# A graph network's last gather adds to rows of x in SBUF instead of filling buffers that VectorE adds

**Profiler page.** The page is one execution under the profiler, slowest core; times in us unless marked ns, Lnnn a source line. Parts: engine busy times, 40 slices in busy tenths (PEclk is TensorE's granted clock), DMA queues, the critical chain, the costliest instruction groups (busy, mean ns, idle before and its releaser), DMA issues.

```text
span 2527.2 us, 36666 instructions
## 1 busy us (share of the span) xinstructions
PE 1990.0 (79%) x8910; PEld 1516.7 (60%) x8910; DVE 1666.9 (66%) x7418; ACT 1286.8 (51%) x3671; POOL 1900.4 (75%) x1969
## 2 busy tenths in 40 slices
PE   3999104999999938874899958979888888888886
PEld 1222103777777726754778846767766766676675
DVE  5999314777777725533566647867777777777774
ACT  0000333677777724432445537767666666666662
POOL 7777776777777777777777777777777777777775
PEclk9999555555555555555555558999999999999998
DMA  6422994555444445899977765443434344444320
GB/s 136 127 54 56 361 390 116 146 151 149 140 140 140 142 122 93 136 138 98 109 130 136 116 125 109 107 104 94 116 82 115 82 115 86 112 97 108 79 35 15
DMA packets 234288, 310.23 MB, mean 123 GB/s; under 512 B 118646, under 2 KB 161821, under 8 KB 234076
## 3 DMA queue, kind: packets, MB, share of 16 engines
q1 hardware_dynamic: 134144, 194.46, 23.4%
q0 software_dynamic: 62720, 61.82, 23.1%
q10 hardware_dynamic: 37212, 51.61, 6.0%
HBM read 194.23 MB, written 116.23 MB: 123 GB/s over the span
## 4 chain that ended last, share of the span: by engine, by line
POOL 38%; PE 18%; issue 14%; DMA 12%; DVE 10%; ACT 4%; SPq 2%; ACTq 1%; POOLq 1%; DVEq 0%
POOL out_dram L542 13%; POOL Y L538 13%; PE ps L627 12%; POOL XS L538 10%; DMA kp<-masks_d 6%; DVE hot_hi L1021 5%; PE ps L710 3%; DVE hot_lo L1020 2%; POOL xdrow L538 2%; ACT h L865 2%; DMA XS<-xaug_d,src_i 1%; DMA xl<-in_x_dram 1%; PE ps L712 1%; ACTq L843 1%; ACT xa L826 1%
## 5 line engine op out<-in xcount | busy, mean ns | idle before, releaser
L542 POOL DMA_INDIRECT out_dram<-xdrow,sidx_i x392 | 387.5, 989 | 127.3 <-issue 117.0
L538 POOL DMA_INDIRECT Y<-hop,slots_i x392 | 382.6, 976 | 119.4 <-issue 118.8
L538 POOL DMA_INDIRECT XS<-xaug_d,src_i x392 | 374.3, 955 | 125.8 <-issue 122.1
L538 POOL DMA_INDIRECT XS<-hop,slots_i x392 | 374.9, 956 | 123.5 <-issue 115.7
L538 POOL DMA_INDIRECT xdrow<-in_x_dram,dst_i x360 | 348.2, 967 | 109.7 <-issue 109.1
L627 PE MATMUL ps<-w,S 65*128 65x64 f32 x1568 | 383.0, 426 | 48.7 <-DVE S L1195 48.7
L627 PEld LDWEIGHTS ps<-w,S 65*128 65x128 f32 x1568 | 385.0, 330 | 50.8 <-DVE S L1195 50.7
L1195 DVE TENSOR_TENSOR_SCAN S<-kp,S,ps 64x512 f32<-64x512 bf16 x194 | 244.7, 1261 | 218.3 <-PE ps L712 129.0
L865 ACT ACTIVATE h<-XD,shift,rstd 128x64 f32<-128x64 f32 x784 | 278.7, 428 | 0.0
L627 PE MATMUL ps<-f_xn,r 128*128 128x192 f32 x784 | 259.1, 412 | 4.0 <-DVE t L1297 3.3
L627 PE MATMUL ps<-w_pair,dT 128*128 128x128 f32 x784 | 239.5, 461 | 0.0
(11 more groups left out here) (227 smaller groups left out, 4067.6 us busy)
## 6 DMA issues: line engine op xcount, KB each, us to landing
xaug_d<-xa ACTq DMA_DIRECT2D x48, 520.0 KB, 11.3
XD<-in_x_dram SPq DMA_DIRECT2D x48, 512.0 KB, 5.3
hop<-zb SPq DMA_DIRECT2D x48, 512.0 KB, 3.5
out_dram<-XD SPq DMA_DIRECT2D x48, 512.0 KB, 5.6
masks<-masks_d SPq DMA_DIRECT2D x24, 1024.0 KB, 6.6
xl<-in_x_dram ACTq DMA_DIRECT2D x36, 512.0 KB, 10.1
xsrc_d<-XS SPq DMA_DIRECT2D x24, 520.0 KB, 5.0
XSb<-xsrc_d SPq DMA_DIRECT2D x24, 520.0 KB
```

Source lines behind the costliest of these rows:

```text
L538: pool.indirect_dma_start(dest, None, table, bass.IndirectOffsetOnAxis(ap=index.bitcast(U32), axis=0)).then_inc(done, 16)
L542: pool.indirect_dma_start(table, bass.IndirectOffsetOnAxis(ap=index.bitcast(U32), axis=0), source, None, bounds_check=N - 1, oob_is_err=Fa ...
```

**Starting point.**

- median of 3 runs: 2528.85 us
- profiled execution: its own time, its span: 2529.16 us, 2527.2 us
- TensorE (matmuls) busy: 1990.0 us (79%)
- GpSimd busy: 1900.4 us (75%)
- VectorE busy: 1666.9 us (66%)
- ScalarE busy: 1286.8 us (51%)
- packets of the GpSimd queue, share of 16 DMA engines: 62720 packets, 61.82 MB, 23.1%

**Task.**

```python
h = relu(layernorm(x))
x = x + gcn(relu(gcn(h, W1, b1)), W2, b2)       # gcn: x @ W, segment_sum over edges, + b
h = relu(layernorm(x))
x = x + pna(h, edge_attr)                        # per edge: [h[dst], h[src], edge_attr @ W_e + b_e] @ W_pre + b_pre,
                                                 # then mean, min, max, std over dst, three scalings, W_post, W_lin
```

**Patch.** The third stage's gather goes into `XSb`, on top of the loaded x rows, with `compute_op=ALU.add`; the 12 buffers `Y` and VectorE's addition are gone, and `x2` holds the destinations' half alone. VectorE's statistics and ScalarE's normalization read the sources' half from `XSb`. A gather waits for its batch's load of `XSb` and no longer for a free `Y`, and a load waits for the normalization (`h_ready3`), not for the addition (`summed`), three batches back. The semaphores of the second stage's gathers count on for the adding ones.

```diff
--- before.py
+++ after.py
@@ -35,7 +35,7 @@
 AFTER = (EB - 4, EB - 3)
 STARTING = EB - 2
 TURN = (*range(EARLY), *BETWEEN, *AFTER, STARTING)
-XS_N, XD_N, XB_N, Y_N, X2_N, R2_N, O_N = 3, 4, 3, 12, 7, 6, 8
+XS_N, XD_N, XB_N, X2_N, R2_N, O_N = 3, 4, 3, 7, 6, 8
 SCATTER = 9
 assert N == (NB - 1) * ROWS + NTAIL * BT and E == (G - 1) * GROUP + ETAIL * TILES
 STEPS = 2 * G
@@ -47,6 +47,11 @@
 
     at = TURN.index(n)
     return sum(groups_in(TURN[t]) * TILES for t in range(at % 3, at, 3))
+
+
+def all_sources(k, q):
+
+    return TILES * sum(groups_in(bq % EB) > q for bq in range(k, 2 * EB, XS_N))
 
 
 def groups_in(batch):
@@ -192,7 +197,7 @@
 
 
         a2 = Room(nc, shared, END)
-        x2 = [a2(f"x2_{n}", [P, 2 * TILES, D]) for n in range(X2_N)]
+        x2 = [a2(f"x2_{n}", [P, TILES, D]) for n in range(X2_N)]
         parts3 = [a2(f"parts3_{n}", [P, 2 * TILES, 6]) for n in range(2)]
         mv3 = [a2(f"mv3_{n}", [P, 2 * TILES, 2]) for n in range(2)]
         std3, rstd3, shift3 = ([a2(f"{t}3_{n}", [P, 2 * TILES]) for n in range(2)] for t in ("std", "rstd", "shift"))
@@ -214,7 +219,6 @@
         XSb = [a3(f"XSb{n}", [P, BT, W]) for n in range(XB_N)]
         XDb = [a3(f"XDb{n}", [P, BT, D]) for n in range(XB_N)]
         HB = [a3(f"HB{n}", [P, BT, D]) for n in range(XB_N)]
-        Y = [a3(f"Y{n}", [P, TILES, D]) for n in range(Y_N)]
         cat = [a3(f"cat{n}", [P, BT, 2 * D]) for n in range(2)]
         masks = [a3(f"masks{n}", [P, 2, ROWS], BF16) for n in range(2)]
 
@@ -266,7 +270,8 @@
         s_deg, s_degT = sem("degree_rows"), sem("degree_rows_turned")
         s_done0 = sem("first_stage_done")
 
-        xs_gathered = [sems(f"xs_gathered{n}", BATCH) for n in range(XS_N)]
+        xs_gathered = [sems(f"xs_gathered_hop2_added{n}", BATCH) for n in range(XS_N)]
+        hop2_added = xs_gathered
         xs_stored, xd_loaded, out_stored1 = sems("xs_stored", XS_N), sems("node_rows_loaded", XD_N), sems(
             "node_rows_stored", XD_N)
         kp_loaded, hop_stored = sems("keep_loaded", 2), sems("hop_stored", 2)
@@ -276,9 +281,9 @@
             sem(t) for t in ("transposed", "dT_ready", "scanned", "hop_product", "dense_product",
                              "hop_ready", "dense_ready"))
 
-        xb_loaded, ec_loaded, mk_loaded = sems("batch_loaded", XB_N), sems("edge_attr_loaded", 2), sems(
-            "masks_loaded", 2)
-        hop2_gathered, out_stored3 = sems("hop2_gathered", Y_N), sems("out_stored", O_N)
+        sb_loaded, xb_loaded, ec_loaded, mk_loaded = sems("sources_loaded", XB_N), sems("ends_loaded", XB_N), sems(
+            "edge_attr_loaded", 2), sems("masks_loaded", 2)
+        out_stored3 = sems("out_stored", O_N)
         summed, halves_ready3, moments_ready3, std_ready3, inverted3, recips3, h_ready3 = (sem(t + "_3") for t in (
             "summed", "halves_ready", "moments_ready", "std_ready", "inverted", "recips", "h_ready"))
         catT_done, hdT_done, catT_ready, hdT_ready, msg_done, ext_done, sums_in, sums_scanned, extremes_scanned = (
@@ -430,8 +435,8 @@
 
                 k, m = b % XB_N, groups_in(b) * TILES
                 if b >= XB_N:
-                    hold(summed, BATCH * (b - XB_N + 1))
-                sp.dma_start(flat(XSb[k][:, 0:m, :]), xsrc_d[b * P:(b + 1) * P, 0:m * W]).then_inc(xb_loaded[k], 16)
+                    hold(h_ready3, BATCH * (b - XB_N + 1))
+                sp.dma_start(flat(XSb[k][:, 0:m, :]), xsrc_d[b * P:(b + 1) * P, 0:m * W]).then_inc(sb_loaded[k], 16)
                 sp.dma_start(flat(XDb[k][:, 0:m, :]), xdst_d[b * P:(b + 1) * P, 0:m * D]).then_inc(xb_loaded[k], 16)
 
             def load_own3(b):
@@ -595,11 +600,15 @@
                 pool.wait_ge(hop_stored[n], 16 * EB)
 
             def own(g):
-                if g >= Y_N:
-                    pool.wait_ge(summed, g - Y_N + 1)
+
+                b, q = divmod(g, BATCH)
+                pool.wait_ge(sb_loaded[b % XB_N], 16 * (b // XB_N + 1))
                 settle(pool)
                 for k in range(TILES):
-                    gather(Y[g % Y_N][:, k, :], hop2, slots_i[:, g, k:k + 1], hop2_gathered[g % Y_N])
+                    index = slots_i[:, g, k:k + 1]
+                    pool.indirect_dma_start(XSb[b % XB_N][:, q * TILES + k, 0:D], None, hop2,
+                                            bass.IndirectOffsetOnAxis(ap=index.bitcast(U32), axis=0),
+                                            compute_op=ALU.add).then_inc(hop2_added[b % XB_N][q], 16)
 
             def results(g):
                 pool.wait_ge(out_ready, g + 1)
@@ -902,7 +911,8 @@
                 need(act, hdT_done, i - 1)
                 for t in range(2 * TILES):
                     to = cat[b % 2][:, q * TILES + t, 0:D] if t < TILES else hd[i % 2][:, t - TILES, :]
-                    ins = A(to, x2[i % X2_N][:, t, :], ACT.Relu, bias=shift3[i % 2][:, t:t + 1],
+                    rows = XSb[b % XB_N][:, q * TILES + t, 0:D] if t < TILES else x2[i % X2_N][:, t - TILES, :]
+                    ins = A(to, rows, ACT.Relu, bias=shift3[i % 2][:, t:t + 1],
                             scale=rstd3[i % 2][:, t:t + 1])
                 ins.then_inc(h_ready3, 1)
 
@@ -1229,16 +1239,18 @@
             def both_ends(i):
                 b, q = divmod(i, BATCH)
                 part = slice(q * TILES, (q + 1) * TILES)
-                dve.wait_ge(xb_loaded[b % XB_N], 48 * (b // XB_N + 1))
-                V.tensor_tensor(x2[i % X2_N][:, TILES:, :], XDb[b % XB_N][:, part, :], HB[b % XB_N][:, part, :], ALU.add)
-                dve.wait_ge(hop2_gathered[i % Y_N], 64 * (i // Y_N + 1))
-                V.tensor_tensor(x2[i % X2_N][:, 0:TILES, :], XSb[b % XB_N][:, part, 0:D], Y[i % Y_N][:, :, :],
+                dve.wait_ge(xb_loaded[b % XB_N], 32 * (b // XB_N + 1))
+                V.tensor_tensor(x2[i % X2_N][:, :, :], XDb[b % XB_N][:, part, :], HB[b % XB_N][:, part, :],
                                 ALU.add).then_inc(summed, 1)
 
             def halves3(i):
+                b, q = divmod(i, BATCH)
+                dve.wait_ge(hop2_added[b % XB_N][q], 16 * all_sources(b % XB_N, q) + 64 * (b // XB_N + 1))
+                for t in range(TILES):
+                    V.bn_stats(parts3[i % 2][:, t, :], XSb[b % XB_N][:, q * TILES + t, 0:D])
                 dve.wait_ge(summed, i + 1)
-                for t in range(2 * TILES):
-                    ins = V.bn_stats(parts3[i % 2][:, t, :], x2[i % X2_N][:, t, :])
+                for t in range(TILES):
+                    ins = V.bn_stats(parts3[i % 2][:, TILES + t, :], x2[i % X2_N][:, t, :])
                 ins.then_inc(halves_ready3, 1)
 
             def moments3(i):
@@ -1291,7 +1303,7 @@
                 dve.wait_ge(xd_stored[2], 16 * len(range(2, EB, 3)))
                 V.tensor_tensor(t1[:, :, :], pF[:, :, 2 * D:3 * D],
                                 frec[:, 2, :, j:j + 1].to_broadcast([P, TILES, D]), ALU.mult).then_inc(final_order, 1)
-                V.tensor_tensor(t0[:, :, :], pF[:, :, 0:D], x2[j % X2_N][:, TILES:, :], ALU.add)
+                V.tensor_tensor(t0[:, :, :], pF[:, :, 0:D], x2[j % X2_N][:, :, :], ALU.add)
                 dve.wait_ge(final_order, 2 * j + 1)
                 for k in range(TILES):
                     ins = V.scalar_tensor_tensor(t2[:, k, :], pF[:, k, D:2 * D], frec[:, 1, k, j:j + 1],
```

**After the run.** New time over old: 1.0937, so slower.

The changed kernel takes 2767.73 us (median of 4 runs, 2765.66 to 2769.86) where the kernel before took 2526.66 us in its 4 runs (2522.71 to 2533.13). The ratio of the runs is 1.0937, with a 95% interval of 1.0918 to 1.0957: 9.4% slower. The two medians lie 241 us apart.

The account below looks back on a forecast made before the run. The prediction took GpSimd to bound the last stage, so 0.4 us gained from VectorE's addition and up to 2 us of later landing made about +2 us: 2531 us, between 2523 and 2635.

Parts of the forecast that it names:

- What bounds the stage: Last stage: GpSimd alone sets the pace, 10.2 us a group of four gathers and four scatters, about 1,000 us for 98 groups.
- What removing VectorE's addition is worth: Last stage: 41.6 us of VectorE work goes, nearly none on the path; only the end shortens, once, by 0.4 us.
- The new waits cost nothing: Last stage: gathers wait for x's load, loads for normalization three batches back; at 10 us a group there is time.
- The price of the adding gather: Last stage: the sum inside the transfer lengthens landing from 3.1 us by one or two; only the last gather pays.
- The likeliest case: Last stage: GpSimd doesn't wait for later landing, so -0.4 + 2 = about +2 us; the same time had chance 0.49.
- The rival that the prediction named: Last stage: more descriptions add 0.24 us to each of 392 gathers, 94 us, near 2623 us; slower had chance 0.38.

**Why the prediction was wrong.**

**What bounds the stage: right.** The prediction had GpSimd alone on the chain of the last stage, at 10.2 us a group of four gathers and four scatters. Its chain held nothing else from 1600 to 2450 us before the change, and nothing else from 1500 to 2690 us after it, and this is why the loss came in full. With the addition inside the transfer each of 392 gathers held GpSimd for 1592 ns and not 976, 241.4 us in all, and the kernel lost 241.1 us. When only two of the four gathers of a group added, it lost 126.6 us.

**What removing VectorE's addition is worth: right.** 41.6 us of work was forecast to be worth at most 0.4 us, because VectorE waited for the gathers just before it. With VectorE's addition gone and a gather that only copies into the rows of x, the kernel took 2529.02 us, beside 2526.39 us for the kernel before, which is no gain.

**The new waits cost nothing: right.** In the same kernel the gathers wait for the load of x and the load for the normalization, and GpSimd showed only issue time before its gathers, 119.4 us, as the kernel before did (118.8 us, and 119.5 us after the change).

**The price of the adding gather: this step failed.** The likeliest case put the addition into the transfer alone: landing 1 or 2 us later, once at the end, and GpSimd's instruction as long as before, for no reason but that GpSimd doesn't wait for the landing; with 0.4 us gained, that made +2 us. It was right about the wait, and landing came 0.6 us later (3.7 us and not 3.1), but the term that it left at nothing was the whole loss: the cost went to GpSimd's instruction. The main cause of the measured outcome is that an adding gather of 128 rows occupies GpSimd for 1592 ns, 616 ns more than a plain one: with the addition alone taken out of the changed kernel, the median gather fell from 1549 to 966 ns and the time from 2767.73 to 2529.02 us; with the addition alone put into 344 of the gathers of the kernel before, the time rose from 2525.69 to 2738.04 us. The rival that the prediction named, that each adding gather takes GpSimd longer because it has more descriptions of transfers to write, put the cost in the right place, but it sized the extra at a quarter of 0.97 us, 94 us in all, where it is 63%. So its 2623 us and the upper bound of 2635 us were far too low. The trace of before has no adding gather and so allowed no bound on that size; a range that leaned on a guessed quarter was too narrow for it.

The reason that this rival gave, more descriptions to write, is neither shown nor excluded. By medians 32 added rows cost 503 ns more than 32 copied ones, 64 rows 493 ns, and 128 rows 583 ns (616 ns by the means), so most of the extra doesn't shrink with the rows; and 128 added rows of 32 columns take as long as of 64. Nor does it follow the packets, of which 32 added rows have 16 more than copied ones and 128 rows have 112 more. The Trainium skill, "DMA: Bandwidth & Descriptors", section "SWDGE vs HWDGE vs iDMA", says that accumulating in a DMA is for GpSimd's software path only, and that a GpSimd core computes the descriptors of each transfer in code; the traces agree with it in that the price of the addition shows as GpSimd's own instruction time. The Trainium skill, "Collectives: The Full Stack", section "The bandwidth ceiling: the fold count and why AG ≠ RS ≠ AR", says that the reduce step of a collective takes two read descriptors for each chunk where a copy takes one; whether that holds for these gathers no run here shows, since the traces count no descriptors, only packets. What GpSimd does in the extra half microsecond that doesn't depend on the rows stays open.

**What to carry to other kernels.**

Before work is moved into a transfer, ask which engine issues the transfer, and whether that engine bounds the stage. Here 425 ns a group were taken from VectorE, which had idle time for them, and paid for with 4 x 616 ns on the engine that bounds the stage. An instruction in a form that the trace doesn't hold (here an indirect DMA with an addition) has an unknown price for its issuer as well as for the data. Before a sum is trusted, one small run of that form is due, or a range that allows for much more than a quarter on the bounding engine: here it was 63%.

**What the runs showed of the hardware.**

- The adding form of an indirect gather holds GpSimd about 0.5 us longer than the copying one at 32 and at 64 rows, and 0.62 us longer at 128 rows (means of 1592 and 976 ns). Adding 128 rows took as long with 128 bytes a row as with 256 (1534 and 1526 ns at the least).
- GpSimd's queue counts 32 packets for a plain gather whatever its rows, and one a row and 16 more for an adding one. The kernel with all 392 gathers adding has 106,624 packets where before there were 62,720, 392 x 112 more; with 128, 128, 64 added rows and 64 copied ones it has 89,376, which is 50,176 for the rest and 98 x (144 + 144 + 80 + 32). Yet the DMA engines' time in that queue was nearly the same, 584 and 597 us; with the addition alone taken out of the changed kernel it was 549 us, with the packets of before.
- Counted from the gather's start, landing took 3.7 us with the addition by the median and 3.1 us without. The 0.6 us are those of GpSimd's instruction: behind its end the data took 2.15 and 2.13 us more, by differences of medians.
